# A graph attention layer with residual and layer norm: the first loads and the last tiles ordered anew

### What does this kernel compute?

```python
Wh = jnp.matmul(h, W).reshape(B, N, H, F).transpose(0, 2, 1, 3)
e = leaky_relu(Wh @ a[:, :, :F] + Wh @ a[:, :, F:], 0.2)      # one score per row and head
att = softmax(where(adj == 0, NEG_INF, e), axis=-1) * adj
h_prime = (att @ Wh).transpose(0, 2, 1, 3).reshape(B, N, H * F)
x = layernorm(x + elu(h_prime))                               # eps 1e-5
```

### What was edited?

At the start: the first x tile is loaded, transposed and split in two halves; the second x tile is loaded after four half rows of W and transposed in the middle of the first matmul group; the third x tile is loaded before the right half of W, and its planes are made after two of its eight splits; adj and a come later; TensorE makes 8 and 10 transposes whose results are not used, before and after the first tile's. In the loop, the norms of tiles 2 and 3 stand ahead of the planes of the third tile on ScalarE. At the end: VectorE adds max(v, 0) to x while ScalarE makes exp(min(v, 0)), then adds exp - 1 with the row sum as a by-product; the variance of three tiles is a Square with accumulation on ScalarE; GpSimd adds no tiles any more; the last tile's factors take one GpSimd instruction instead of four; VectorE norms both halves of it. All engines read the flag and branch without waiting for the last stores, and SyncE waits for these behind the branch.

```diff
-            for t in range(T):
-                engine.wait_ge(y_out[t], 16 * B)
-            engine.wait_ge(left_out, 16)
             with engine.If(is_wide > 0):
+                for t in range(T):
+                    engine.wait_ge(y_out[t], 16 * stored(B, t))
+                engine.wait_ge(left_out, 16)
+                engine.wait_ge(right_out, 16)
                 with engine.Fori(B, 2 * B) as b:
                     batch(b)
...
-            load_stage(0, 0)
+            def load_w(k, c):
+                sp.dma_start(w_stage(k, c), w_rows[k][:, cols(c)]).then_inc(w_in[c][k], 16)
+
+            sp.dma_start(x_stage[:, 0, cols(0)], x_rows[0, 0][:, cols(0)]).then_inc(first_in, 16)
+            sp.dma_start(x_stage[:, 0, cols(1)], x_rows[0, 0][:, cols(1)]).then_inc(stage_in[0], 16)
+            for k in range(K // 2):
+                load_w(k, 0)
             load_stage(0, 1)
-            for c in range(C):
-                for k in range(K):
-                    sp.dma_start(w_stage(k, c), w_rows[k][:, cols(c)]).then_inc(w_in[c][k], 16)
-                if c == 0:
-                    load_adj(0, 0)
-                    load_adj(0, 1)
+            for k in range(K // 2, K):
+                load_w(k, 0)
+            sp.wait_ge(xT_turned, 1)
+            load_stage(0, 2)
+            for k in range(K):
+                load_w(k, 1)
+            load_adj(0, 0)
+            load_adj(0, 1)
+            sp.wait_ge(xT_turned, 2)
+            load_stage(0, 3)
             sp.dma_start(p_sb[:, :, :].rearrange("p s d -> p (s d)"),
                          a_row.rearrange("a h two f -> a (h two f)").partition_broadcast(P)).then_inc(a_in, 16)
-            sp.wait_ge(xT_turned, 1)
-            load_stage(0, 2)
-            sp.wait_ge(xT_turned, 2)
-            load_stage(0, 3)
             load_next_stage(1, 0, 1)
             turn_x(0, 2)
...
                 store_y(B - 1, t)
             sp.wait_ge(left_normed, 1)
             sp.dma_start(out_rows[B - 1, T - 1][:, cols(0)], x_sb[:, T - 1, cols(0)]).then_inc(left_out, 16)
-            for t in range(T):
-                sp.wait_ge(y_out[t], 16 * B)
-            sp.wait_ge(left_out, 16)
...
             wide_path(sp, wide_batch, wide_end)
+            for t in range(T):
+                sp.wait_ge(y_out[t], 16 * stored(B, t))
+            sp.wait_ge(left_out, 16)
+            sp.wait_ge(right_out, 16)
...
-            def residual(b, t):
-                pool.wait_ge(elu_done, 4 * b + t + 1)
-                pool.wait_ge(x_in[t], 16 * (b + 1))
-                pool.tensor_tensor(x_sb[:, t, :], p_sb[:, t % 2, :], x_sb[:, t, :], ALU.add).then_inc(added_done, 1)
+            def last_factor():
+
+                t = T - 1
+                pool.wait_ge(last_eps_done, 1)
+                pool.tensor_tensor(rstd[:, t:t + 1], var_eps[:, t:t + 1], minus_half[:, :], ALU.pow
+                                   ).then_inc(rstd_done, 1)
...
             whole_loop(pool, batch)
             count_excess(B - 1, 1, 2)
-            for t in range(T):
-                if t < T - 1:
-                    residual(B - 1, t)
-                if t > 0:
-                    norm_factors(B - 1, t - 1)
-            norm_factors(B - 1, T - 1)
+            for t in range(T - 1):
+                norm_factors(B - 1, t, LAST_BATCH)
+            last_factor()
...
-                pe.wait_ge(stage_in[t], 16)
+                if t == 0:
+                    pe.wait_ge(first_in, 16)
+                else:
+                    pe.wait_ge(stage_in[t], 16)
                 for k in range(K):
+                    if t == 0 and k == K // 2:
+                        pe.wait_ge(stage_in[t], 16)
                     mm = pe.transpose(pairs[:, TURN_PAIR[t], k * P:(k + 1) * P],
                                       x_stage[:, t, k * P:(k + 1) * P], ident[:, :])
+                    if t == 0 and k == K // 2 - 1:
+                        mm.then_inc(first_turned, 1)
                 mm.then_inc(xT_turned, 1)
+
+            def idle_turns(count):
+
+                for i in range(count):
+                    pe.transpose(pairs[:, IDLE_PAIR, i % K * P:(i % K + 1) * P], ident[:, :], ident[:, :])
...
             def wh_half(t, c, w_arrives):
                 for k in range(K):
                     if w_arrives:
                         pe.wait_ge(w_lo_done, K * c + k + 1)
+                    if w_arrives and c == 0 and k == K // 2:
+                        turn_x(1)
+                        pe.wait_ge(xT_lo_done, 1)
                     for i, (xs, ws) in enumerate(((xT_hi, w_hi), (xT_hi, w_lo), (xT_lo, w_hi))):
...
-                        if c == 0:
+                        if c == 0 and t == 0:
+                            pe.wait_ge(first_lo_done, 1)
+                        elif c == 0:
                             pe.wait_ge(xT_lo_done, t + 1)
...
             pe.wait_ge(consts, 6)
+            idle_turns(8)
             turn_x(0)
-            turn_x(1)
+            idle_turns(10)
             whole_loop(pe, batch)
...
-            def norm_right():
-                t = T - 1
-                act.wait_ge(shift_done, 4 * B)
-                act.activation(x_sb[:, t, cols(1)], x_sb[:, t, cols(1)], ACT.Identity,
-                               bias=shift[:, t:t + 1], scale=rstd[:, t:t + 1]).then_inc(normed, 1)
-
-            def norm(b, t):
-                act.wait_ge(shift_done, 4 * b + t + 1)
+            def square(t):
+
+                act.wait_ge(mean_part_done, t + 1)
+                act.activation(v_sb[:, t, :], x_sb[:, t, :], ACT.Square, bias=mean_part[:, t:t + 1], scale=-1.0 / 32,
+                               accum_out=mean_var[:, t, 1:2]).then_inc(squared, 1)
+
+            def norm(b, t, before=0):
+                act.wait_ge(shift_done, 4 * b + t + 1 - (APART if before == WIDE else 0))
                 act.activation(x_sb[:, t, :], x_sb[:, t, :], ACT.Identity,
                                bias=shift[:, t:t + 1], scale=rstd[:, t:t + 1]).then_inc(normed, 1)
...
                 split_wh(b, 2, before, WH_PAIR[2])
+                if before > 0:
+                    norm(p, 2)
+                    norm(p, 3)
                 if after > 0:
                     part_planes(b + 1, 2, 1)
-                if before > 0:
-                    norm(p, 2)
-                    norm(p, 3)
                 keep_adj(b, s, 3, before)
-            split_x(0, 0, True)
-            for c in range(C):
-                for k in range(K):
-                    act.wait_ge(w_in[c][k], 16)
-                    act.activation(w_hi[:, k, cols(c)], w_stage(k, c), ACT.Identity).then_inc(w_hi_done, 1)
-                if c == 0:
-                    split_x(0, 1, True)
+            def split_first(right):
+                act.wait_ge(xT_turned if right else first_turned, 1)
+                ks = slice(K // 2, K) if right else slice(0, K // 2)
+                act.activation(xT_hi[:, 0, ks, :], pairs[:, TURN_PAIR[0], cols(right)].rearrange("p (k i) -> p k i", i=P),
+                               ACT.Identity).then_inc(xT_hi_done if right else first_hi_done, 1)
+
+            def split_w(k, c):
+                act.wait_ge(w_in[c][k], 16)
+                act.activation(w_hi[:, k, cols(c)], w_stage(k, c), ACT.Identity).then_inc(w_hi_done, 1)
+
+            split_first(0)
+            split_w(0, 0)
+            split_first(1)
+            for k in range(1, K):
+                split_w(k, 0)
+            split_x(0, 1, True)
+            split_w(0, 1)
+            split_w(1, 1)
             part_planes(0, 2, 0)
+            for k in range(2, K):
+                split_w(k, 1)
             whole_loop(act, batch)
...
             raise_powers(B - 1, FIRST)
@@ -723,15 +785,17 @@
             raise_powers(B, LAST)
             exp_v(B - 1, 0, LAST_BATCH)
             exp_v(B - 1, 1, LAST_BATCH)
+            square(0)
             exp_v(B - 1, 2, LAST_BATCH)
+            square(1)
             norm(B - 1, 0)
             exp_half(0, left_below_done, left_exp_done)
             exp_half(1, below_done, exp_done)
+            square(2)
             norm(B - 1, 1)
             norm(B - 1, 2)
-            norm_right()
-            act.wait_ge(normed, 4 * B)
-            act.dma_start(out_rows[B - 1, T - 1][:, cols(1)], x_sb[:, T - 1, cols(1)]).then_inc(y_out[T - 1], 16)
+            act.wait_ge(right_normed, 1)
+            act.dma_start(out_rows[B - 1, T - 1][:, cols(1)], x_sb[:, T - 1, cols(1)]).then_inc(right_out, 16)
...
                                   ).then_inc(done, 1)
-            def elu_half(c, done):
+
+            def above(t):
+                n = 4 * (B - 1) + t
+                dve.wait_ge(v_done, n + 1)
+                dve.wait_ge(x_in[t], 16 * B)
+                dve.scalar_tensor_tensor(out=x_sb[:, t, :], in0=v_sb[:, t, :], scalar=0.0, in1=x_sb[:, t, :],
+                                         op0=ALU.max, op1=ALU.add).then_inc(elu_done, 1)
+
+            def finish(t):
+                n = 4 * (B - 1) + t
```

(171 more changed lines are left out.)

26 lines of the change are left out of this document (13 added, 13 removed).

### What does the profiler show before the change?

The page is one execution under the profiler, slowest core; times in us unless marked ns, Lnnn a source line. Parts: engine busy times, 40 slices in busy tenths (PEclk is TensorE's granted clock), DMA queues, the critical chain, the costliest instruction groups (busy, mean ns, idle before and its releaser), DMA issues.

```text
span 1896.7 us, 25182 instructions
## 1 busy us (share of the span) xinstructions
PE 1864.8 (98%) x8210; PEld 1543.3 (81%) x8210; DVE 1471.4 (78%) x1887; ACT 1072.9 (57%) x1331; POOL 220.0 (12%) x590
## 2 busy tenths in 40 slices
PE   8999999999999999999999999999999999999995
PEld 6888888888888888888888888888888888888884
DVE  4877787777977778877779777888777797777886
ACT  5555565455555555654555555556555555555554
POOL 0011100111101111001111011110011110111103
PEclk9999999999999999999999999999999999999997
DMA  7675556765566765567655667555776656675543
GB/s 239 162 204 158 139 156 193 197 179 151 148 182 180 204 159 141 156 193 197 175 153 149 183 180 201 160 144 156 193 196 180 151 148 183 180 197 162 137 125 127
DMA packets 408058, 323.35 MB, mean 170 GB/s; under 512 B 340192, under 2 KB 340192, under 8 KB 407904
## 3 DMA queue, kind: packets, MB, share of 16 engines
q1 hardware_dynamic: 407888, 322.77, 63.0%
q10 hardware_dynamic: 144, 0.26, 0.0%
HBM read 173.02 MB, written 67.11 MB: 127 GB/s over the span
## 4 chain that ended last, share of the span: by engine, by line
PE 64%; DVE 11%; DMA 7%; issue 7%; ACT 5%; SPq 4%; POOL 2%; DVEq 0%; ACTq 0%; POOLq 0%
PE pairs L438 48%; PE pairs L504 16%; DMA turning<-turning 7%; ACT turning L588 2%; DVE p_sb L860 2%; SPq L277 2%; DVE stats L879 2%; DVE v_sb L855 1%; DVE prod L788 1%; ACT x_sb L666 1%; DVE wh_lo L781 1%; SPq L249 1%; DVE x_sb L866 1%; POOL rstd L377 1%; DVE e_row L793 1%
## 5 line engine op out<-in xcount | busy, mean ns | idle before, releaser
L438 PE MATMUL pairs<-w_hi,xT_hi 128*128 128x512 f32 x2048 | 798.2, 390 | 5.3 <-DVE xT_lo L766 3.2
L438 PE MATMUL pairs<-w_lo,xT_hi 128*128 128x512 f32 x2048 | 797.9, 390 | 0.0
L438 PE MATMUL pairs<-w_hi,xT_lo 128*128 128x512 f32 x2048 | 797.9, 390 | 0.0
L438 PEld LDWEIGHTS pairs<-w_hi,xT_hi 128*128 128x128 f32 x2048 | 385.3, 188 | 86.4 <-DVE xT_lo L766 4.1
L438 PEld LDWEIGHTS pairs<-w_hi,xT_lo 128*128 128x128 f32 x2048 | 385.2, 188 | 80.1
L438 PEld LDWEIGHTS pairs<-w_lo,xT_hi 128*128 128x128 f32 x2048 | 385.2, 188 | 79.8
L588 ACT ACTIVATE turning<-x_stage 128x2048 uint16<-128x2048 uint16 x126 | 239.3, 1899 | 272.5 <-DMA turning<-turning 269.3
L504 PE MATMUL pairs<-wh_hi,adjT 128*128 128x512 f32 x992 | 386.0, 389 | 0.3 <-DVE prod L788 0.3
L504 PE MATMUL pairs<-wh_lo,adjT 128*128 128x512 f32 x992 | 385.9, 389 | 0.0
L775 DVE COPY x_joined<-turning 128x2048 uint16<-128x2048 uint16 x126 | 168.3, 1336 | 191.5 <-DMA turning<-turning 190.9
L666 ACT ACTIVATE x_sb<-x_sb,shift,rstd 128x1024 f32<-128x1024 f32 x127 | 154.3, 1237 | 170.1 <-POOL shift L383 168.2
(11 more groups left out here) (72 smaller groups left out, 1141.2 us busy)
## 6 DMA issues: line engine op xcount, KB each, us to landing
x_stage<-in_x SPq DMA_DIRECT2D x128, 512.0 KB, 3.7
x_sb<-in_x SPq DMA_DIRECT2D x128, 512.0 KB, 4.0
out<-x_sb SPq DMA_DIRECT2D x127, 512.0 KB, 3.9
adj_int<-in_adj SPq DMA_DIRECT2D x128, 256.0 KB, 3.4
v_sb<-in_W SPq DMA_DIRECT2D x8, 256.0 KB, 7.2
x_sb<-in_W SPq DMA_DIRECT2D x8, 256.0 KB, 7.7
adjT_b<-adj_b SPq DMA_TRANSPOSE x128, 3.5
turning<-turning SPq DMA_TRANSPOSE x126, 5.3
```

The costliest lines, as they stand in the source:

```text
L438: mm = pe.matmul(pairs[:, WH_PAIR[t], cols(c)], xs[:, t % 2, k, :], ws[:, k, cols(c)], start=(k == 0 and i == 0), stop=(k == K - 1 and i = ...
```

### What were the times without the change?

| | |
|---|---|
| median of 3 runs | 1900.06 us (1899.29 to 1900.95) |
| profiled execution | 1898.54 us |
| its span in the trace | 1896.7 us |
| mean granted TensorE clock | 0.994 |
| PE busy | 1864.8 us (98%), 8210 instructions |
| PEld busy | 1543.3 us (81%) |
| DVE busy | 1471.4 us (78%) |
| ACT busy | 1072.9 us (57%) |
| POOL busy | 220.0 us (12%) |

### Faster or slower?

New time over old: 0.9946, so faster.

The kernel after takes 1889.49 us (median of 6 runs, 1887.19 to 1890.33), the kernel before in the same comparison 1899.39 us (6 runs, 1897.44 to 1900.95). The ratio is 0.9946, 95% interval 0.9933 to 0.9959: 10.3 us less, 7.8 to 12.7 us.

The account below looks back on a forecast made before the run. TensorE, busy for 98% of the span, was taken to set the time, so gains come before its first full-speed matmul or after its last. 1900 - 5 (start) - 5 (end) - 1.5 (branch) gave about 1888.5 us, range 1885 to 1893.

Parts of the forecast that it names:

- 5 us at the start: Start: no 3.2 us waits for x low parts, and the first matmul group done some 2 us earlier; about 5 us.
- 5 us at the end: End: fewer VectorE passes, no collision, fewer GpSimd instructions; last halves normed near 1884.5 instead of 1889.3, about 5 us.
- 1.5 us from the branch ahead of the stores: After the last store's issue: the early branch hides perhaps 1.5 us of the last 7.1 us.
- the swap of norms and planes in the loop: Loop: should cost nothing, since the planes mostly wait for transfers; no gain was counted.
- the unused transposes: Start: keep TensorE going; with the second x tile behind four W pieces, first matmul near 8 us, not 9.77.
- about four half-tile passes: End: max(v, 0) added beside exp and three tiles' moments on ScalarE take about this many passes off VectorE.
- the collision with GpSimd: End: VectorE and GpSimd hinder each other, a half tile's add taking 2.72 us against 0.69 us alone; this goes.
- 3.2 us of waits for the third and fourth tile gone: Start: third tile loaded before W's right half, its chain starting about 7 us earlier, so TensorE's 3.2 us waits go.
- 2 us in the first group of matmuls: Start: first matmul near 8 us instead of 9.77 us, and the first group done some 2 us earlier.
- the strongest way to lose time: Loop: third tile's xT_lo 0.4 us late in 31 batches loses 12 us, about 1901 or 1905 us; slower: chance 0.02.

### Why was the prediction right, and where its steps missed?

The forecast was 1888.5 us, 11.5 us less, as 5 us at the start, 5 us at the end and 1.5 us from the branch ahead of the stores, with the swap of norms and planes in the loop worth nothing. Measured were 1889.49 us, 10.3 us less (7.8 to 12.7 us). The total was right; the shares were not, and that their errors cancelled is luck: the profiles show 7.7 us for end and branch, about 1 us for the start and about 2 us for the swap.

Nine executions were profiled: the kernel before, the whole change twice, and the six other kernels that were tried: five with a part of the change, one with the adds moved alone. TensorE has the same 240 matmuls in each of them ahead of the first neighbour sum, and the same work from there to its last matmul, so the stretches can be compared (all in us; the wait is TensorE's in the loop for a score product; the issue is that of the last store):

| kernel | start / swap / end | first sum starts | from it to last matmul | wait | last matmul to issue | to the span's end |
|---|---|---|---|---|---|---|
| before | old / old / old | 71.16 | 1803.07 | 0.3 | 15.36 | 22.47 |
| start alone | new / old / old | 69.86 | 1805.80 | 1.9 | 15.52 | 22.94 |
| end and branch alone | old / old / new | 71.47 | 1807.52 | 3.1 | 8.91 | 15.31 |
| before, last batch's adds on VectorE | old / old / old | 69.67 | 1803.87 | 1.0 | 15.22 | 22.36 |
| swap alone | old / new / old | 70.78 | 1802.54 | 0 | 15.54 | 22.68 |
| all but the swap | new / old / new | 70.72 | 1803.30 | 0.3 | 8.91 | 15.08 |
| all but the unused transposes | new / new / new | 69.41 | 1802.55 | 0 | 8.90 | 14.54 |
| whole change, first profile | new / new / new | 67.72 | 1802.54 | 0 | 8.91 | 15.04 |
| whole change, second profile | new / new / new | 71.11 | 1802.54 | 0 | 8.90 | 14.45 |

**The main cause is the end.** With the new end and the early branch alone the kernel took 1897.18 us where the kernel before took 1904.36 us, ratio 0.9953 (0.9935 to 0.9971). From the last matmul to the last store's issue every kernel with the old end takes 15.2 to 15.5 us, and every one with the new end 8.9 us (four profiles and five). To the end of the span it is 22.4 to 22.9 us against 14.5 to 15.3 us, on average 7.7 us less. That is 7 to 8 us of the 10.

**The size of the end.** The step said 5 us for the end and 1.5 us for the branch; the profiles before and after give 6.45 and 0.98 us. It said that about four half-tile passes and the collision with GpSimd would leave VectorE. The collision did, the passes did not: from the first scale of the last batch to the last norm VectorE makes 27 half-tile passes before and 28 after. The new formula takes as many more for elu and sum as go for the variances, and the last tile's second half is normed by VectorE too. So VectorE is busy only 1.34 us less (18.30 us against 19.64 us), which is less than the 2.0 us of the collision. The rest is idle time, 1.40 us instead of 6.26 us, and the forecast did not count it: before, VectorE waited 1.34 us for exp, 2.66 us for two of GpSimd's adds and 1.97 us for the last factors of GpSimd; after, it adds max(v, 0) to x while exp is made, there are no adds of GpSimd, and the last factor keeps it waiting for 0.66 us. By these rows GpSimd's adds were the largest part, 4.7 us with wait and collision, then exp and the last factors with 1.3 us each, against 0.4 us in which VectorE now waits for TensorE and 0.7 us of work that came in. The parts of the new end were not run one by one, nor was the branch.

**The collision of VectorE and GpSimd** was given as a reason for the gain: a half add took 2.72 us beside GpSimd's add, against 0.69 us. It was there, but to remove it is not enough. With the three adds moved from GpSimd to VectorE and nothing else changed, the half add took 0.69 us and the time stayed: ratio 0.9999 (0.9984 to 1.0013). The 2.0 us won, and the 2.7 us of waits for GpSimd's adds, were spent on 3.7 us of adds and 1.0 us more of waiting for exp. What pays in the new formula, by this account, is that no third pass has to be placed on either engine; ScalarE makes the variances instead. The Trainium skill, page "GPSIMD Engine Reference", section "Specifications", says that GpSimd's SBUF interfaces are shared with VectorE and that they contend when a VectorE instruction has two SBUF inputs. The trace agrees, 2.72 us against 0.69 us.

**The size of the start.** The step said 5 us: 3.2 us of waits for the third and fourth tile gone, and 2 us in the first group of matmuls. This is the step that failed by most. In the profiles before and after, the first group gained 0.97 us (its successor, the 25th matmul, starts at 15.75 instead of 16.72 us), but the kernel before had a slow first group in that run: over all nine profiles the 25th matmul starts at 14.88 to 16.72 us with the old start and at 15.75 to 16.53 us with the new one. The first matmul comes earlier and the group ends no earlier, for W's pieces still arrive one behind another, and the second tile's transposes moved between them. The waits for the third and fourth tile fell from 3.25 us only to 2.39 us. The transposing transfer of the third tile was issued at 18.21 us instead of 25.91 us, 7.7 us earlier, as forecast, but landed 10.0 us later instead of 5.4 us (10.0 to 10.9 us in the five profiles with the new start, 5.2 to 5.7 us in the four with the old one), most likely because it was issued behind the loads of W, adj and x. The third tile starts 3.08 us sooner, and the fourth, whose planes need the same buffer, then waits 2.13 us. The first neighbour sum starts 3.44 us sooner in these two profiles, but 1.58 us of this is a fall of the granted clock that the profile before had and this one had not. Over all profiles it starts at 70.77 us on average with the old start (four) and at 69.76 us with the new one (five), and the two groups overlap: about 1.0 us. The timed runs say more: 4.6 us (2.5 to 6.9) for the start alone, and 1.6 us for what is left of the whole change beside the swap alone (9.9 us) once 8.2 us of end are taken off. Between 1 and 5 us is what can be said. Which of the new orders at the start brings it was not tried.

**The swap in the loop** was forecast to cost nothing and to bring nothing, and stood as the strongest way to lose time; the loop was said to have no idle time to give. The swap brings some. In the kernel before, the order of ScalarE puts two norms, 2.34 us, between a late transposing transfer and the high part of Wh, and TensorE then waits for the score product: 0.3 to 3.1 us in the five profiles without the swap, never in the four with it. From the first neighbour sum to the last matmul the four take 1802.54 or 1802.55 us, on two chips, and the five 0.5 to 5.0 us more, 2.2 us on average. The step failed because it read one profile, whose loop had 0.3 us of waits. In the timed runs the swap alone took 1897.98 us against 1900.35 us, ratio 0.9991 (0.9981 to 1.0000), and its runs lay within 2.4 us instead of 7.3 us; the interval of that ratio touches 1, so how much of the 1.7 to 2.5 us holds on average is open.

**The unused transposes** were counted as keeping TensorE ready. Without them the whole change took 1889.40 us, and the third and fourth tile started between their times in the two profiles with them. They bring nothing that can be measured. The slow first matmuls on which this step rested were those of one run: three other profiles with the old start have them 0.23 to 0.31 us apart from the first on.

The ratios of start, end and swap alone multiply to 0.9920; the whole change measured 0.9946 in the first comparison and 0.9931 (0.9914 to 0.9949) on the chip where the swap was tried. The three intervals together are wide enough for either. The averages of the profiles, 7.7, 1.0 and 2.2 us, add up to 10.9 us against the 10.3 us measured.

### What carries over to other kernels?

At an end that runs on one vector engine, count what it waits for as well as what it does: a formula that needs one pass fewer on the two engines that share the work, and lets the engine work while another makes the slow function, brought 6.5 us here, and moving the same pass from one engine to the other brought nothing. In a fixed order of an engine, put work that is ready ahead of the instruction that waits for a transfer, not behind it; one good profile does not show that there is slack, so look at the spread of the runs too. A transfer that is issued early among busy loads gains less than it was moved by: 7.7 us earlier in the issue were 3.1 us in the landing here. And before two profiles are subtracted, look at how far profiles of the same kernel lie apart: the first neighbour sum of the whole change started at 67.72 us in one and at 71.11 us in the other.

### What did the runs show of the hardware?

A transposing transfer took longer when the DMA was busy ahead of it. Its issue took 3.29 us and it landed after 5.4 us where the DMA's busy share in the 3.9 us ahead was 0.34; it took 8.09 us and landed after 10.0 us behind the W and adj loads, with a share of 1.05. The other seven profiles agree: 3.4 to 3.5 us in the three with the old start, 7.4 to 8.9 us in the four with the new one. The issue after:

```profile
18.21 8.09 SPq L289 DMA_TRANSPOSE turning<-turning  x1
```

TensorE's granted clock fell to its lower level, 1.2 GHz, at the end of or behind a wait of 2.3 to 3.4 us in seven of nine profiles, for 3.4 us in six of them, which cost about 1.6 us, and for 6.8 us in the one with the 3.4 us wait. In the other two, whose longest waits were 2.13 and 2.55 us, it did not fall. Two stretches, of the kernel before behind its 2.38 us wait and of the second profile of the whole change behind its 2.51 us wait (the third number from the end is the granted clock):

```profile
37.00:40.00 3.00, 3.00 (x9) 2.32 (x7) 0.00 (x0) 0.00 (x0) 0.00 (x0) 0.50 1.11 222
```

```profile
48.00:51.00 3.00, 3.00 (x8) 2.30 (x7) 3.00 (x4) 2.13 (x2) 0.00 (x0) 0.50 0.59 133
```

With the old start it always came behind the third tile's wait; with the new one, where it came (three of five profiles), behind the fourth's, so that about 1.6 us of what seemed won up to the fourth tile were given back there. The Trainium skill, page "TensorE: Matmul & The Clock Gate", section "What's actually happening", describes the throttled clock as the default state, which activity releases. The spacing at the very start agrees with it, 0.42 to 0.56 us from one to the next for the first seven matmuls of the kernel before and 0.23 us later, although the granted clock of that stretch is shown as 1.00. It is not so in every run: the profiles with the end alone, the adds on VectorE and the swap alone have the old start too, without unused transposes, and their matmuls come 0.23 to 0.31 us apart from the first one on.

GpSimd's one-column pow took 0.55 us alone, and 1.47 and 1.53 us in the new end while VectorE ran passes with two inputs:

```profile
1868.07 1.47 POOL L413 TENSOR_TENSOR rstd<-var_eps,minus_half 128x1 f32<-128x1 f32 x1
...
1871.73 1.53 POOL L413 TENSOR_TENSOR rstd<-var_eps,minus_half 128x1 f32<-128x1 f32 x1
```

It cost nothing there, since both were ahead of their norms; the last one ran alone in 0.55 us. So did the one before it, beside a VectorE pass with one input:

```profile
1876.31 0.69 DVE L1043 BATCH_NORM_STATS2 stats<-x_sb 128x6 f32<-128x512 f32 x1
1876.40 0.55 POOL L413 TENSOR_TENSOR rstd<-var_eps,minus_half 128x1 f32<-128x1 f32 x1
```
